# Decoder layer: router steps moved from VectorE to GpSimd, attention values and first scores in other blocks

## The edit

- Router: what had two SBUF operands on VectorE (tall, gsum, the gate's difference, geps, the product of gate and ginv) goes to GpSimd as seven steps (`gshare0` to `gshare6`); gsum's maximum becomes a reduction over two columns (`either`). The subtraction of the row's maximum goes into the exponential on ScalarE (`bias=less_peak`, one instruction for each half of the tile).
- Y: two heads of one block of four share the 128 partitions (keys of one head on partitions 0 to 63, of the other on 64 to 127); 32 products of 128x32 blocks into one bank instead of 64 of 64x32 blocks into two. `vp` holds zeros beside each head's values.
- First scores: 32 products of 128 columns instead of 16 of 256. V: 16 products with 32 columns of weights and 64 moving columns, instead of 2 with 128 and 128; its copy is two instructions of 64 partitions.
- All orders and banks are new, those of ScalarE, of the loads and of the first and last tiles too (not shown).

```diff
--- before
+++ after
@@ -25,12 +25,13 @@
 PART = 32
 PARTS = P // PART
 NV = PART // HD
-VALUE_PAD = PART - HD
+NZ = NV // 2
+PITCH = PART + HD
 DK = 64
 LN_EPS = 1e-5
 TOP_EPS = 1e-10
-GATE_STEPS = 16
-GEPS_STEP = 14
+GATE_STEPS = 11
+SHARE_STEPS = 7
 SUM_STEPS = 24
...
 JOBS = [
-    ("PT0a", "B7", 1), ("FF0", "B0", -1), ("K2_0", "B5", 2), ("K2_1", "B2", 2), ("K2_3", "B3", 2),
-    ("FF1", "B4", -1), ("FF4", "B5", -1), ("X1T", "B6", 2), ("V", "B3", 3), ("FF5", "B2", -1),
-    ("K2_2", "B7", 2), ("Q2_2", "B1", 2), ("Q2_0", "B6", 2), ("FF2", "B7", -1), ("FF6", "B5", -1),
-    ("PT1a", "B3", 1), ("PT0b", "B0", 1), ("Q2_1", "B6", 2), ("FF3", "B1", -1), ("FF7", "B0", -1),
-    ("Q2_3", "B6", 2), ("K", "B7", 4), ("Q", "B2", 4), ("S2_0", "P2", 2), ("AC0", "P3", 1),
-    ("S2_1", "P0", 2), ("PT1b", "B3", 1), ("S1_0", "B2", 4), ("Y", "P3", 3), ("X2T", "B4", 0),
-    ("V2_0", "B5", 2), ("S1_1", "B3", 4), ("PR", "B7", 3), ("S1_2", "B6", 4), ("LG", "B4", 0),
-    ("S1_3", "B1", 4), ("AC1", "P2", 1), ("V2_2", "B7", 2), ("V2_3", "B0", 2), ("V2_1", "B4", 2),
-    ("WO0", "B5", 1), ("WO1", "", 1), ("heads0", "P0", None), ("heads1", "P1", None), ("heads2", "P2", None),
+    ("PT0b", "B3", 2), ("K2_1", "B1", 3), ("K2_2", "B2", 3), ("V2_0", "B6", 3), ("K2_3", "B7", 3),
+    ("AC0", "P1", 2), ("X1T", "B7", 3), ("FF5", "B1", 0), ("FF0", "B5", 0), ("K2_0", "B7", 3),
+    ("Q2_3", "B0", 3), ("Q", "B6", 5), ("FF4", "B2", 0), ("Q2_2", "B3", 3), ("FF6", "B4", 0),
+    ("Q2_1", "B7", 3), ("FF1", "B3", 0), ("Q2_0", "B0", 3), ("FF2", "B5", 0), ("Y", "B6", 4),
+    ("X2T", "B0", 1), ("PT1a", "B3", 2), ("PT1b", "B2", 2), ("PR", "B0", 4), ("LG", "B7", 1),
+    ("S2_0", "P1", 3), ("AC1", "P0", 2), ("S2_1", "P2", 3), ("K", "B6", 5), ("FF7", "B7", 0),
+    ("V2_1", "B0", 3), ("V2_2", "B6", 3), ("S1_0", "B2", 5), ("V2_3", "B3", 3), ("S1_1", "B0", 5),
+    ("FF3", "B1", 0), ("S1_2", "B5", 5), ("S1_3", "B4", 5), ("V", "B3", 5), ("WO0", "B6", 2),
+    ("PT0a", "B7", 3), ("WO1", "", 2), ("heads0", "P0", None), ("heads1", "P1", None), ("heads2", "P2", None),
 ]
...
 ORDER = {
...
     "DVE": """
-        gate7@-1 attended@0 gate8@-1 gate9@-1 var1@2 gate10@-1 pieces2@3 stats2@0 allow3@3 gate11@-1 p1_2@3 gate12@-1 pieces3@3
-        gate13@-1 row_inv1@1 gate14@-1 p1_3@3 gate15@-1 x1_lo@2 weigh0@-1 var2@0 weigh1@-1 weigh2@-1 weigh3@-1 stats3@-1 row_max0@2
-        less_max0@2 var3@-1 row_max1@2 less_max1@2 projected@3 logits@0 row_sum0@2 gate0@0 row_sum1@2 stats1@3 gate1@0 allow0@4
-        allow1@4 gate2@0 pieces0@4 gate3@0 row_inv0@2 gate4@0 p1_0@4 gate5@0 pieces1@4 gate6@0 p1_1@4 allow2@4
+        pieces0@4 pieces1@4 gate4@0 p1_0@4 attended@1 p1_1@4 gate5@0 allow2@4 gate6@0 stats2@1 pieces2@4 var2@1 p1_2@4 gate7@0
+        allow3@4 x1_lo@3 gate8@0 row_sum1@2 gate9@0 row_inv1@2 gate10@0 pieces3@4 p1_3@4 weigh0@0 weigh1@0 weigh2@0 projected@4
+        stats1@4 var1@4 logits@1 gate0@1 row_max0@3 less_max0@3 row_max1@3 less_max1@3 row_sum0@3 gate1@1 row_inv0@3 weigh3@0 gate2@1
+        stats3@0 gate3@1 var3@0 allow0@5 allow1@5
     """,
     "POOL": """
-        context_lo@2 bias_x1@1 root1@2 shares1@1 root2@0 next_x_hi@4 next_x_lo@4 root3@-1 x2_hi@0 context_hi@3 shares0@2 x2_lo@0
+        root1@3 x2_lo@0 bias_x1@2 gshare1@0 gshare2@0 next_x_hi@5 gshare3@0 gshare4@0 gshare5@0 next_x_lo@5 gshare6@0 root2@1
+        shares1@2 x2_hi@1 context_hi@4 gshare0@1 shares0@3 context_lo@4 root3@0
     """,
 }
-FIRST_TURN, LAST_TURN = 1, NT - 5
+FIRST_TURN, LAST_TURN = 1, NT - 6
...
-        vp = sb("vp", [P, VALUE_PAD + NR * H * PART])
+        vp = sb("vp", [P, NB, PARTS, NZ * PITCH])
-        p1 = sb("p1", [P, NB, NR, NV, T])
+        p1 = sb("p1", [P, PARTS, NB, NZ, T])
...
-        power, one, scratch = sb("power", [P, NR]), sb("one", [P, 1]), sb("scratch", [P, GATE_STEPS])
+        power, one, scratch = sb("power", [P, NR]), sb("one", [P, 1]), sb("scratch", [P, 16])
-        lmax, lsum = sb("lmax", [P, NR]), sb("lsum", [P, NR])
+        less_peak, lsum = sb("less_peak", [P, NR]), sb("lsum", [P, NR])
-        tsum, tall, tinv = sb("tsum", [P, NR]), sb("tall", [P, NR]), sb("tinv", [P, NR])
+        either, tall, tinv = sb("either", [P, NR, 2]), sb("tall", [P, NR]), sb("tinv", [P, NR])
+        tsum = either[:, :, 1]
+        top_eps, scaled = sb("top_eps", [P, NR]), sb("scaled", [P, NR])
...
             def v(tile):
                 pe.wait_ge(xT_in, 16 * (tile + 1))
-                for r in range(NR):
-                    last = mm(ps("V")[:, C * r:C * r + C], xT[:, P * r:P * r + P], w_attn_sb[:, 2 * C:3 * C])
+                w_v = w_attn_sb[:, 2 * C:3 * C].rearrange("p (g z n) -> p z g n", z=2, n=NZ * HD)
+                for b in range(NB):
+                    for z in range(2):
+                        for half in range(2):
+                            rows = 64 * z + 32 * half
+                            last = mm(ps("V")[rows:rows + 32, T * b:T * b + T], xT[:, T * b + 32 * half:T * b + 32 * half + 32], w_v[:, z])
                 return last
             def s1(tile):
...
                 wait_emptied(pe, "Q", tile)
                 wait_emptied(pe, "K", tile)
-                for r in range(NR):
+                for b in range(NB):
                     for g in range(PARTS):
-                        for s in range(2):
-                            rows, b = slice(PART * g, PART * g + PART), 2 * r + s
-                            done = mm(ps(f"S1_{g}")[64 * s:64 * s + 64, NV * T * r:NV * T * r + NV * T], kT[rows, b], qm[rows, b].rearrange("p v t -> p (v t)"))
-                            if r == NR - 1 and s == 1:
+                        for z in range(2):
+                            rows = slice(PART * g, PART * g + PART)
+                            done = mm(ps(f"S1_{g}")[64 * z:64 * z + 64, NZ * T * b:NZ * T * b + NZ * T], kT[rows, b], qm[rows, b, NZ * z:NZ * z + NZ].rearrange("p v t -> p (v t)"))
+                            if b == NB - 1 and z == 1:
                                 done.then_inc(full[f"S1_{g}"], 1)
             def y(tile):
                 wait_emptied(pe, "V", tile)
                 for g in range(PARTS):
                     wait_emptied(pe, f"S1_{g}", tile)
-                pe.sem_inc(heads_begun, 1)
-
-
-                for r in range(NR):
-                    for v in range(NV):
+
+
+                for b in range(NB):
+                    for v in range(NZ):
                         for g in range(PARTS):
-                            for s in range(2):
-                                keys, place = slice(64 * s, 64 * s + 64), VALUE_PAD + PART * (H * r + NV * g + v) - HD * v
-                                last = mm(ps("Y")[PART * g:PART * g + PART, 512 * s + T * r:512 * s + T * r + T], vp[keys, place:place + PART], p1[keys, g, r, v],
-                                          v == 0, v == NV - 1)
+                            last = mm(ps("Y")[PART * g:PART * g + PART, T * b:T * b + T], vp[:, b, g, PART * v:PART * v + PART], p1[:, g, b, v], v == 0, v == NZ - 1)
                 return last
             def pr(tile):
...
             def move_y(tile):
                 wait_used(act, "PR", -1, "Y", tile)
-                halves = ps("Y").rearrange("p (s n) -> p s n", s=2)[:, :, 0:NR * T].rearrange("p s (r t) -> p s r t", r=NR)
-                move("Y", tile, yT[:].rearrange("p (r s t) -> p s r t", r=NR, s=2), halves, 1e-3)
+                move("Y", tile, yT[:], ps("Y")[:, 0:TOK], 1e-3)
             def x1T_high(tile):
                 wait_full(act, "X1T", tile)
...
             def move_values(tile):
+
+                wait_full(act, "V", tile)
                 wait_used(act, "Y", -1, "V", tile)
-                move("V", tile, vp[:, VALUE_PAD:].rearrange("p (n c) -> p n c", c=PART)[:, :, 0:HD], ps("V")[:, 0:NR * C].rearrange("p (n c) -> p n c", c=HD))
+                for z in range(2):
+                    rows = slice(64 * z, 64 * z + 64)
+                    last = copy(vp[rows].rearrange("p b g (v q) -> p (b g) v q", v=NZ)[:, :, :, NZ * HD * z:NZ * HD * z + HD],
+                                ps("V")[rows, 0:TOK].rearrange("p (n v c) -> p n v c", v=NZ, c=HD))
+                last.then_inc(emptied["V"], 1)
             def experts_base(tile):
-                act.wait_ge(gate_steps, GATE_STEPS * tile + GEPS_STEP + 1)
+                act.wait_ge(share_steps, SHARE_STEPS * tile + 6)
                 wait_emptied(act, "FF4", tile - 1)
                 for r in range(NR):
                     nc.scalar.activation(base3[:, r], x2[:, r], ACT.Identity, bias=geps[:, r:r + 1]).then_inc(base3_ready, 1)
...
                 last.then_inc(normed[n], 1)
             def logit_exp(tile):
-                act.wait_ge(gate_steps, GATE_STEPS * tile + 2)
-                nc.scalar.activation(prob[:, :, 0:E], logit[:], ACT.Exp).then_inc(logit_exp_ready, 1)
+
+                act.wait_ge(gate_steps, GATE_STEPS * tile + 1)
+                wait(act, share_steps, SHARE_STEPS * tile - 3)
+                for r in range(NR):
```

(136 more changed lines are left out.)

69 lines of the change are left out of this document (29 added, 40 removed).

## The program it belongs to

```python
# first attention: H = 16 heads, hd = 8; T = 64 tokens
qkv = x @ W_attn
q, k, v = jnp.split(qkv, 3, axis=-1)           # then to (B, H, T, hd)
att = jnp.einsum('bhid,bhjd->bhij', q, k) * (1.0 / math.sqrt(hd))
att = jnp.where(causal[None, None], att, -jnp.inf)
att = polymax(att)     # x > 0: x**2 + 1; -100 <= x <= 0: 1 - x / 100; else 0; all / 1000
y = jnp.einsum('bhij,bhjd->bhid', att, v)
y = y.transpose(0, 2, 1, 3).reshape(B, T, C) @ W_proj
...
# mixture of experts
logits = jnp.einsum('bsh,eh->bse', tokens, router_w) + router_b
probs = jax.nn.softmax(logits, axis=-1)
top_p, top_i = jax.lax.top_k(probs, TOP_K)
top_p = top_p / (jnp.sum(top_p, axis=-1, keepdims=True) + EPS)
gate = gate.at[jnp.arange(T)[:, None], flat_i].add(flat_p)
acc = jnp.maximum(jnp.sum(gate, axis=-1), EPS)
for e in range(E):
    out = out + x @ expert_w[e] * gate[:, e:e + 1]
out = (out / acc[:, None]).reshape(B, S, H)
out = out + EPS * jnp.sum(top_p, axis=-1, keepdims=True)
...
x = _layernorm(x + attn(x)); x = _layernorm(x + xattn(x, ctx)); x = _layernorm(x + ffn(x))
```

## Baseline

| what | before |
|---|---|
| median of 3 runs | 1055.31 us (1054.46 to 1058.92) |
| the profiled execution's own time | 1056.21 us |
| its span | 1054.4 us |
| TensorE busy | 966.8 us (92%), 18264 matmuls |
| VectorE busy | 945.4 us (90%), 2984 instructions |
| ScalarE busy | 747.5 us (71%), 1542 instructions |
| GpSimd busy | 394.7 us (37%), 681 instructions |
| granted TensorE clock, mean | 0.986 of full speed |
| chain that ended last | TensorE 55%, issue 17%, VectorE 17%, ScalarE 5% |

### One profiled run, no edit

The page is one execution under the profiler, slowest core; times in us unless marked ns, Lnnn a source line. Parts: engine busy times, 40 slices in busy tenths (PEclk is TensorE's granted clock), DMA queues, the critical chain, the costliest instruction groups (busy, mean ns, idle before and its releaser), DMA issues.

```text
span 1054.4 us, 47071 instructions
## 1 busy us (share of the span) xinstructions
PE 966.8 (92%) x18264; PEld 853.8 (81%) x18264; DVE 945.4 (90%) x2984; ACT 747.5 (71%) x1542; POOL 394.7 (37%) x681
## 2 busy tenths in 40 slices
...
DMA packets 41868, 21.00 MB, mean 20 GB/s; under 512 B 18912, under 2 KB 40928, under 8 KB 41824
## 3 DMA queue, kind: packets, MB, share of 16 engines
...
## 4 chain that ended last, share of the span: by engine, by line
PE 55%; issue 17%; DVE 17%; ACT 5%; DVEq 2%; POOL 1%; SPq 1%; DMA 0%; ACTq 0%; POOLq 0%
PE ps L422 49%; PE ps L547 4%; DVE gate L906 3%; DVE allowed L818 2%; ACT oT L611 2%; ACT relu L638 2%; DVE sums L854 1%; DVE stats L771 1%; DVE ps L825 1%; DVE left L890 1%; PE ps L570 1%; DVE p L830 1%; DVE x1T_lo L786 1%; SPq L394 1%; DVEq L865 1%
## 5 line engine op out<-in xcount | busy, mean ns | idle before, releaser
L854 DVE SCALAR_TENSOR_TENSOR sums<-ps,gate,sums 128x128 f32<-128x128 f32 x896 | 237.1, 336 | 3.7 <-ACT x L726 3.0
L973 POOL TENSOR_TENSOR p<-p,rowinv 128x1024 f32<-128x1024 f32 x64 | 121.9, 1905 | 82.4 <-DVE rowinv L807 82.4
L611 ACT ACTIVATE q2T<-ps 128x512 f32<-128x512 f32 x128 | 76.3, 597 | 88.4 <-PE ps L422 87.8
L963 POOL TENSOR_TENSOR rstd<-mv,ln_eps_tile 128x2 f32<-128x2 f32 x96 | 18.9, 197 | 288.3 <-DVE mv L777 288.2
L422 PEld LDWEIGHTS ps<-wo_sb,oT 128*128 128x128 f32 x1024 | 119.3, 192 | 3.4 <-ACT oT L611 0.7
L422 PE MATMUL ps<-wo_sb,oT 128*128 128x128 f32 x1024 | 120.1, 275 | 0.3 <-ACT oT L611 0.3
L422 PE MATMUL ps<-ex_hi,x2T_hi 128*128 128x512 f32 x256 | 107.8, 421 | 4.8 <-DVE sums L854 3.1
L726 ACT ACTIVATE x<-residual,shift,rstd 128x128 f32<-128x128 f32 x192 | 84.1, 486 | 38.9 <-POOL shift L968 37.9
L793 DVE TENSOR_REDUCE rowmax<-ps 128x16 f32<-128x1024 f32 x64 | 77.5, 1211 | 30.1 <-PE ps L422 30.1
L422 PE MATMUL ps<-ex_lo,x2T_hi 128*128 128x512 f32 x256 | 101.9, 398 | 0.0
L422 PE MATMUL ps<-ex_hi,x2T_lo 128*128 128x512 f32 x256 | 101.4, 396 | 0.0
...
## 6 DMA issues: line engine op xcount, KB each, us to landing
...
```

The costliest lines, as they stand in the source:

```text
L611: return nc.scalar.activation(dst, src, ACT.Copy, scale=scale, bias=bias)
L854: done = V.scalar_tensor_tensor(after, ps(f"FF{4 * r + q}")[:, C * e:C * e + C], gate[:, r, 4 * q + e:4 * q + e + 1], before, ALU.mult, AL ...
L973: G.tensor_tensor(weights, weights, rowinv[:, r].unsqueeze(2).broadcast_to([P, H, T]), ALU.mult).then_inc(p2_ready, 1)
```

## On the chip

Faster: a run takes 4.2% less time than it did.

The changed kernel takes 1011.58 us (median of 4 runs, 1009.06 to 1013.58), against 1054.96 us for the kernel before in the same runs: ratio 0.958, 95% interval 0.9547 to 0.9612.

What follows compares the result with a forecast made beforehand. TensorE and VectorE were taken to share the limit. Per turn 0.4 (stop) + 0.32 (Y) - 0.04 (scores) = about 0.7 us, over 32 tiles 22 us: 1055 - 22 = 1033 us, 8 chances in 10 for 1015 to 1053 us.

Steps and rivals of the forecast that it cites:

- Fill and drain I take as unchanged: Time before the loop is full and behind it: forecast to stay the same, while 32 tiles save 22 us.
- VectorE's relief: In the turn, x1T_lo no longer queues behind VectorE's long product: about 0.4 us of TensorE's 0.6 us stop comes back.
- the cheaper Y: On TensorE, Y goes from 128 records in 1.48 us to 64 in 1.16 us: 0.32 us less a turn.
- the stop of 0.6 us for x1T_lo: TensorE's only long stop in a turn, before the first matmul on x1T; about 0.4 us expected back.
- with slack: The second ScalarE copy of the values and the GpSimd steps were taken to fall on engines that have time to spare.
- The relief of VectorE: Router steps leave VectorE for GpSimd and one small reduction comes in: more than 2 us of a turn relieved.
- scores 0.04 more: On TensorE, 64 score records of 128 columns at 18.1 ns take 1.16 us instead of 1.12 us.
- V unchanged: On TensorE, the products of V were taken to cost the same a turn as before.
- The rival, that a score record keeps its 35 ns at half the columns: On TensorE, scores cost 1.12 us more a turn, making about 1061 us; slower by over 0.5% had chance 0.13.

## Review

### Why the prediction was too small by half

**Main cause.** The saving is 43.4 us, and most of it comes from the new orders. The router change and the new blocks together, in the old orders, took 1046.97 us against 1055.48 us: 8.5 us. From there to the changed kernel, 1011.58 us, it is 35.4 us, and only orders and banks differ. The new orders were not run with the old router and blocks, so what they give without these is open. Moving three GpSimd steps in the old order gave 14.2 us of it (1032.74 us). Put back into the changed kernel one at a time, the old order of the first tiles cost 15.0 us (1026.58 us) and that of the last tiles 7.4 us (1019.01 us). Of the 15.0 us some 6 may belong to the seam between two orders: the router and the blocks in the old orders throughout reached the eighth set of scores at 202.3 us, against 193.0 us in the changed kernel and 208.1 us with the old first tiles put back. These differences overlap and do not add up to 35.4 us. They are also uncertain by about 2 us, since the kernel before took 1054.96, 1055.48 and 1056.86 us in the three sets of runs that they compare.

**The step that failed: "Fill and drain I take as unchanged".** Fill and drain are the time until the loop is full and the time behind it. 29.3 of the profile's 45.7 us were saved outside the 24 turns between the eighth and the last of the 32 sets of first scores, one for each tile (19.4 ahead, 9.9 behind). The forecast priced turns alone: 0.7 us each, 16.8 us for these 24 and about 5 us for the other eight of its 32, so it lacks some 24 us there. Two things were in the trace of before to be seen:

- TensorE waited 9.85 us for the second tile's xT_lo, with all three sets of transposes of the head weights still to do behind that wait. The new order does one set, k2T's, ahead of it; the other two stay behind, at 21.86 and 23.57 us. The second set of scores starts at 29.24 us instead of 31.81 us. TensorE's timeline before, then after:

```profile
21.06 0.55 PE L422 MATMUL ps<-xT_hi,w_qk_hi 128*128 128x256 f32 x1 [9.85 <-POOL xT_lo L955]
...
21.84 1.91 PE L442 MATMUL ps<-const,v 128*128 128x128 f32 x8
23.54 1.28 PE L442 MATMUL ps<-const,k2T 128*128 128x128 f32 x8
24.65 1.04 PE L442 MATMUL ps<-const,q2T 128*128 128x128 f32 x8
```

```profile
15.99 1.97 PE L456 MATMUL ps<-const,k2T 128*128 128x128 f32 x8 [2.75 <-DVE p L853]
21.09 0.55 PE L436 MATMUL ps<-xT_hi,w_qk_hi 128*128 128x256 f32 x1 [3.13 <-POOL xT_lo L967]
```

- Up to the eighth set of scores the runs of short matmuls broke off, Y's the longest, and TensorE waited for nothing that the profile shows ("issue"). The waits of TensorE in the first 215 us put down to it: in us, times, longest; before, with the new blocks alone in the old orders, and after the whole change.

```profile
PE ps L422 <- issue: 14.8, 16, 2.3
```

```profile
PE ps L423 <- issue: 7.4, 12, 1.4
```

```profile
PE ps L436 <- issue: 4.5, 4, 1.3
```

The worst of these breaks is in the timeline before, and the scores behind it took 1.82 us, where they take 1.12 us in the loop:

```profile
104.76 1.23 PE L422 MATMUL ps<-p,vp 64*32 64x64 f32 x103
108.32 0.43 PE L422 MATMUL ps<-p,vp 64*32 64x64 f32 x25 [2.33 <-issue]
...
114.68 1.82 PE L422 MATMUL ps<-qm,kT 32*64 32x256 f32 x32
```

The granted clock there, before and with the new blocks alone in the old orders (window and length; busy us of TensorE, its weight loads, VectorE, ScalarE and GpSimd with their counts; the clock third from the end):

```profile
110.00:120.00 10.00, 8.70 (x127) 6.43 (x120) 7.42 (x9) 5.68 (x11) 0.10 (x1) 0.69 0.01 2
```

```profile
110.00:120.00 10.00, 9.56 (x68) 8.58 (x68) 9.79 (x44) 6.42 (x14) 6.71 (x11) 1.00 0.06 17
```

Before, the mean of 0.69 is 0.50 up to 116 us and about full speed behind. With the new blocks alone Y has 64 records instead of 128, and 7.4 of the 14.8 us of such stops are gone: those inside Y fell from 7.6 to 1.3 us, while those inside the products of the softmax with the values (p2T,v) rose from 1.6 to 4.2 us. In this stretch the clock stays at its upper level, and the eighth scores came 10.2 us earlier. That the stops and the clock are all of the 10.2 us is a reading of the traces, not a test. What gave the rest of the 19.4 us ahead of the 24 turns, and which wait the new order of the last tiles removed, was not isolated.

**The turn: right in size, wrong in cause.** The forecast had 0.7 us a turn from VectorE's relief (0.4) and the cheaper Y (0.32 less 0.04). The turn lost 0.68 us, but with both parts in the old orders it lost nothing (30.28 against 30.17 us): VectorE had its relief and the stop of 0.6 us for x1T_lo was gone, but TensorE then waited for x2T_lo and cT_lo, low parts of two matmul operands, which GpSimd had queued behind a product of 1.9 us. After three GpSimd steps were moved (x2T_lo ahead of that product, cT_lo ahead of two router steps, one router step behind the product) the turn was 29.75 us, and 0.45 of the 0.53 us lay at these two waits; what took it to 29.49 us in the changed kernel was not isolated. That 0.68 us meets the 0.7 us is therefore in part luck. The forecast put the GpSimd steps on an engine "with slack". Its busy share allows that (82 us in 200), but slack is not the same as having each result in time.

**The relief of VectorE** was forecast at over 2 us a turn. Its busy time of a turn fell from 195.38 / 200 x 30.17 = 29.5 to 186.04 / 200 x 29.49 = 27.4 us: right. Why the two products that went to GpSimd were so long on VectorE (tall and the product of gate and ginv, 714 and 1341 ns) is seen when both engines' timelines before are laid side by side, first GpSimd's:

```profile
523.11 0.75 POOL L1009 TENSOR_TENSOR x1b<-x,bo_sb 128x256 f32<-128x256 f32 x1
...
527.42 1.91 POOL L973 TENSOR_TENSOR p<-p,rowinv 128x1024 f32<-128x1024 f32 x1 [1.89 <-DVE rowinv L807]
```

```profile
523.16 0.71 DVE L892 SCALAR_TENSOR_TENSOR tall<-lsum,tsum 128x2 f32<-128x2 f32 x1
...
528.03 1.34 DVE L906 TENSOR_TENSOR gate<-gate,ginv 128x32 f32<-128x32 f32 x1
```

Each ends within 0.04 us of the GpSimd step that was running (523.87 against 523.86 us, 529.37 against 529.33 us): most of their time was waiting. The shortest of the 32 executions of each took 148 and 166 ns. The Trainium skill, "SBUF — State Buffer", section "Who interferes with whom", says that a VectorE instruction with two SBUF inputs contends with a GpSimd instruction that reads SBUF, and that the later of the two is held until the first is done. The rows agree.

**The blocks.** Forecast from the lengths of records: Y 0.32 us less, scores 0.04 more, V unchanged. Measured from start to start: Y 0.39 less, scores 0.09 more, V 0.12 more, so 0.18 us less instead of 0.28. The rival, that a score record keeps its 35 ns at half the columns, did not come true: 64 records in 1.21 us are 19 ns each.
